# Destination pass of a graph layer on one core: float32 records, windows and one-hots in place of three bf16 words

**Profile.** How to read it: one execution, slowest core, us unless ns; L and a number is a source line. 1 busy time by engine, 2 the same in 40 slices (tenths; PEclk the granted TensorE clock), 3 DMA queues, 4 the chain that set the end, 5 groups by cost and what they waited for, 6 DMA issues and landing times.

```text
span 1619.7 us, 28924 instructions
## 1 busy us (share of the span) xinstructions
PE 880.8 (54%) x8466; PEld 635.9 (39%) x8466; DVE 995.8 (61%) x2746; ACT 552.6 (34%) x1726; POOL 848.1 (52%) x863
## 2 busy tenths in 40 slices
PE   0120145787888788888795113545455445455553
PEld 0010022555555555565574102433334333333442
DVE  9899944677777777778795113444455444444553
ACT  0300123444444444444451213333344333333430
POOL 4733175566656666666610755555566555555400
PEclk9985556899989989889998555555555555555555
DMA  1000012688777877777797114787688767887889
GB/s 42 0 0 0 15 39 57 159 224 225 206 199 201 218 211 209 206 205 214 215 256 225 27 31 100 180 203 176 161 184 195 174 165 178 201 189 180 190 204 205
DMA packets 486483, 253.92 MB, mean 157 GB/s; under 512 B 417657, under 2 KB 449373, under 8 KB 486323
## 3 DMA queue, kind: packets, MB, share of 16 engines
q1 hardware_dynamic: 376066, 157.65, 39.3%
q10 hardware_dynamic: 85168, 75.08, 15.4%
q0 software_dynamic: 25088, 19.32, 7.0%
HBM read 159.45 MB, written 92.43 MB: 156 GB/s over the span
## 4 chain that ended last, share of the span: by engine, by line
ACT 20%; ACTq 19%; another core or an unknown queue 18%; issue 16%; DVE 15%; PE 9%; DMA 2%; SPq 1%; POOL 1%; DVEq 0%; POOLq 0%
ACTq L680 10%; ACT hn L759 6%; ACT xa L665 4%; ACTq L712 3%; ACTq L686 3%; ACT rec L706 3%; ACT hid L693 2%; ACTq L673 2%; DVE ka L976 2%; DVE kb L976 2%; ACT rec L700 2%; DVE ka L977 2%; DVE kb L977 1%; PE p_m L1428 1%
## 5 line engine op out<-in xcount | busy, mean ns | idle before, releaser
L589 POOL DMA_INDIRECT xa<-node_table,gi x392 | 370.7, 946 | 340.8 <-ACT hn L759 142.5
L577 POOL DMA_INDIRECT xa<-in_edge_attr_dram,gi x392 | 402.0, 1026 | 266.7 <-issue 94.9
L759 ACT ACTIVATE hn<-xa,nmr,rstd 128x64 f32<-128x64 f32 x392 | 140.4, 428 | 340.9 <-issue 292.0
L1228 DVE RECIPROCAL rstd<-sd 128x4 f32<-128x4 f32 x98 | 17.5, 178 | 303.9 <-ACT sd L751 210.5
L700 ACT CAST rec<-p_m 128x256 bf16<-128x256 f32 x164 | 60.7, 370 | 292.7 <-remote 259.6
L1480 PE MATMUL p_g<-ident,hn 128*128 128x128 f32 x196 | 64.9, 431 | 156.1 <-ACT hn L759 94.8
L1125 DVE TENSOR_TENSOR_SCAN feats<-c_rows,feats,p_g 64x512 f32<-64x512 f32 x97 | 122.9, 1267 | 16.4 <-PE p_g L1412 8.2
L693 ACT ACTIVATE hid<-p_z,bias_z 128x512 f32<-128x512 f32 x98 | 113.1, 1154 | 53.9 <-issue 23.2
L1428 PE MATMUL p_m<-w_s,hid 128*128 128x64 f32 x784 | 121.2, 300 | 6.6 <-issue 6.5
L1127 DVE TENSOR_TENSOR_SCAN feats<-c_rows,feats,p_g 32x512 f32<-32x512 f32 x97 | 123.3, 1271 | 1.4
L1420 PE MATMUL p_z<-feats,w_s 96*128 96x512 f32 x196 | 119.5, 695 | 3.4 <-DVE feats L1127 2.6
(11 more groups left out here) (277 smaller groups left out, 1820.1 us busy)
## 6 DMA issues: line engine op xcount, KB each, us to landing
records<-rec ACTq DMA_DIRECT2D x196, 196.0 KB
win<-records SPq DMA_DIRECT2D x392, 85.8 KB
node_table<-dout SPq DMA_DIRECT2D x49, 512.0 KB
din<-node_table SPq DMA_DIRECT2D x49, 512.0 KB
out_dram<-dout SPq DMA_DIRECT2D x49, 512.0 KB
din<-in_x_dram SPq DMA_DIRECT2D x48, 512.0 KB
c_rows<-rows_src ACTq DMA_DIRECT2D x141, 128.0 KB
win<-records SPq DMA_DIRECT2D x392, 42.9 KB
```

Source lines behind the costliest of these rows:

```text
L577: g.indirect_dma_start(out=xa[n % XRING][:, t, 0:FE], out_offset=None, in_=edge_attr, in_offset=bass.IndirectOffsetOnAxis(ap=gi[0][:, BT * ...
L589: g.indirect_dma_start(out=xa[k % XRING][:, t, :], out_offset=None, in_=T, in_offset=bass.IndirectOffsetOnAxis(ap=gi[1][:, BT * n + t:BT * ...
L759: last = s.activation(hn[n % 2][:, t, :], xa[k % XRING][:, t, :], ACT.Relu, bias=nmr[n % 2][:, t:t + 1], scale=rstd[n % 2][:, t:t + 1])
```

**Starting point.**

| what | value |
|---|---|
| measured time, median of 3 (lowest, highest) | 1385.85 us (1384.37, 1390.17) |
| span of the profiled execution | 1619.7 us |
| stretch 1040 to 1520 us of it, in the destination pass | 72 blocks |
| busy in this stretch: PE, PEld, DVE, ACT, POOL | 240.02, 184.92, 229.00, 184.07, 271.29 us |
| mean granted TensorE clock in it | 0.51 |
| mean DMA share in it, rate | 0.78, 182 GB/s |
| one block's records, one block's eight windows | 196 KB, 8 x 42.9 KB |
| one block's dense rows read, and written | 256 KB each |

**Reference program.**

```python
batch0 = zeros((100000,), int32)
h = maximum(_layernorm(x), 0)                       # its result is not used by layer 0
# layer 0, by source node: sum, max, mean and count of the edges' 32 attributes
seg_sum, seg_max, cnt = segment_sum(edge_attr, src), segment_max(edge_attr, src), segment_sum(ones, src)
seg_mean = seg_sum / maximum(cnt, 1)
seg_max = where(cnt > 0, seg_max, 0)
h = relu(concatenate([seg_sum, seg_max, seg_mean, u[batch0]], axis=1) @ W1 + b1)
x = x + (h @ W2 + b2)
# layer 1, by destination node
h = maximum(_layernorm(x), 0)
agg = segment_sum(h[src], dst, num_segments=100000)
x = x + relu(agg @ W.T + b)
```

**Change tried.** In the destination pass the records keep 64 float32 values and the node (66 words, in the place of 98), copied from PSUM by one ScalarE copy. The two subtractions on VectorE and the copies of upper and middle words go. Windows and one-hots of this pass are float32 and lie in the memory of a setup tile; the one-hots come from one operation that adds the block's first node and compares with the record's node. TensorE makes one float32 product for a window in place of three bf16 products, eight for a block. The stages after the convolution come one block earlier. GpSimd presets the constant rows of the new windows and one-hots after its last gather of the source pass. Buffers of the setup are moved to make room (left out below). The source pass keeps its form.

```diff
--- before.py
+++ after.py
@@ -34,6 +34,8 @@
 KEY = 96
+REC1 = 66
+KEY1 = 64
 GROUPS = 800
@@ -54,10 +56,11 @@
 SRC_REC, SRC_WIN, SRC_HOT, SRC_EXP, SRC_ADD, SRC_PUT = 2, 5, 7, 8, 9, 11
-DST_TAKE, DST_CONV, DST_UP, DST_REC, DST_WIN, DST_HOT, DST_EXP, DST_ADD, DST_PUT = 2, 3, 4, 5, 9, 11, 12, 13, 15
+DST_TAKE, DST_CONV, DST_REC, DST_WIN, DST_HOT, DST_EXP, DST_ADD, DST_PUT = 2, 3, 4, 8, 10, 11, 12, 14
 assert BLOCKS % 2 == 0 and N <= BLOCKS * STEP and PAD % STEP == 0
...
 assert BT * REC <= DUMMY // P * D
+assert HRING * STEP + WRING * PER * REC1 <= SPAN * GROUPS // 2
@@ -69,7 +72,7 @@
     rows_dst = nc.dram_tensor("rows_dst", [1, POS], F32).ap()
-    recs = [nc.dram_tensor(f"records{s}", [(BLOCKS + 1) * BLK, REC], F32).ap() for s in range(2)]
+    recs = [nc.dram_tensor(f"records{s}", [(BLOCKS + 1) * BLK, width], F32).ap() for s, width in enumerate((REC, REC1))]
@@ -167,7 +169,9 @@
         in_group = sb("in_group", [P, SPAN], F16)
-        above = sb("above", [P, SPAN, GROUPS], F16)
+        shared = sb("shared", [P, SPAN * GROUPS], F16)
+        above = shared[:, :].rearrange("p (k g) -> p k g", g=GROUPS)
+        shared_f = shared[:, :].bitcast(F32)
         sign_out = sb("sign_out", [P, COLS])
@@ -184,11 +188,15 @@
         hid = [sb(f"hid{b_}", [P, BLK]) for b_ in range(2)]
+        dn_i, ds_i = hid[0][:, :].bitcast(I32), hid[1][:, :].bitcast(I32)
         rec = [sb(f"rec{b_}", [P, BT, REC]) for b_ in range(RRING)]
...
         rel = [sb(f"rel{b_}", [P, 8, 2], BF16) for b_ in range(2)]
-        oneh = [[sb(f"oneh{s}_{b_}", [P, *shape, UNIT], BF16) for b_ in range(HRING)] for s, shape in enumerate(((PER // 2, 3), (PER,)))]
+        oneh = [sb(f"oneh{b_}", [P, PER // 2, 3, UNIT], BF16) for b_ in range(HRING)]
+        hot1 = [shared_f[:, STEP * b_:STEP * (b_ + 1)].rearrange("p (s n) -> p s n", n=UNIT) for b_ in range(HRING)]
+        win1 = [shared_f[:, HRING * STEP + PER * REC1 * b_:HRING * STEP + PER * REC1 * (b_ + 1)].rearrange("p (s r) -> p s r", r=REC1) for b_ in range(WRING)]
+        rec1 = [t[:, :, :].rearrange("p t r -> p (t r)")[:, 0:BT * REC1].rearrange("p (t r) -> p t r", r=REC1) for t in rec]
         din = [sb(f"din{b_}", [P, 2, BLK]) for b_ in range(2)]
@@ -360,7 +370,7 @@
-                sp.dma_start(recs[s][BLOCKS * BLK:, :].rearrange("(p t) r -> p (t r)", t=BT), pad_rec[:, 0:BT * REC]).then_inc(s_tail, 16)
+                sp.dma_start(recs[s][BLOCKS * BLK:, :].rearrange("(p t) r -> p (t r)", t=BT), pad_rec[:, 0:BT * (REC, REC1)[s]]).then_inc(s_tail, 16)
             for t in (T, out):
@@ -389,7 +399,7 @@
                     else:
-                        sp.dma_start(win[g % WRING][0:WP, q, :], recs[side][bass.ds(at[q], WP), :]).then_inc(win_in[g % WRING], 16)
+                        sp.dma_start(win1[g % WRING][0:WP, q, :], recs[side][bass.ds(at[q], WP), :]).then_inc(win_in[g % WRING], 16)
@@ -425,6 +435,7 @@
             with sp.If(sp.value_load(fast[0:1, 0:1], min_val=0, max_val=1)):
+                sp.wait_ge(s_preset1, WRING)
                 for n in range(BLOCKS + DST_PUT + 2):
@@ -511,6 +522,8 @@
             link(g.tensor_copy(node_of[:, :], node_i16[:, :]))
+            link(g.iota(block_node[:, :].bitcast(I32), [[1, STEP]], base=0, channel_multiplier=0))
+            link(g.tensor_copy(block_node[:, :], block_node[:, :].bitcast(I32)))
             link(g.iota(base_i[:, :], [[UNIT, GROUPS]], base=0, channel_multiplier=0))
@@ -559,11 +572,9 @@
             pool.wait_ge(s_wts, 1)
-            for t in oneh[0]:
+            for t in oneh:
                 link(g.memset(t[96:P, :, :, :], 0.0))
                 link(g.tensor_copy(t[96:P, :, 0:2, :], mask[0][96:P, 0:1].unsqueeze(2).unsqueeze(3).to_broadcast([P - 96, PER // 2, 2, UNIT])))
-            for t in oneh[1]:
-                link(g.tensor_copy(t[96:P, :, :], mask[1][96:P, 0:1].unsqueeze(2).to_broadcast([P - 96, PER, UNIT])))
             for r, (t, w) in enumerate(zip(win, win_words)):
@@ -593,6 +604,16 @@
                 gather_attr(n)
+            for b_ in range(XRING):
+                pool.wait_ge(gathered[b_], 16 * BT * len(range(b_, BLOCKS, XRING)))
+            pool.wait_ge(s_base, 2)
+            for t in hot1:
+                link(g.tensor_copy(t[96:P, :, :], ident[96:P, P - 1:P].unsqueeze(2).to_broadcast([P - 96, PER, UNIT])))
+            for r, t in enumerate(win1):
+                link(g.memset(t[96:P, :, :], 0.0))
+                g.tensor_tensor(t[96:P, :, 0:D], b_bc[96:P, :].unsqueeze(1).to_broadcast([P - 96, PER, D]),
+                                ident[96:P, P - 1:P].unsqueeze(2).to_broadcast([P - 96, PER, D]), ALU.mult).then_inc(s_preset1, 1)
+                pool.wait_ge(s_preset1, r + 1)
             pool.wait_ge(s_fast, 1)
@@ -677,7 +698,7 @@
                 for q in range(PER // 2):
-                    s.dma_start(win[g % WRING][0:WP, PER // 2 + q, :], recs[1][bass.ds(at[q], WP), :]).then_inc(win_in[g % WRING], 16)
+                    s.dma_start(win1[g % WRING][0:WP, PER // 2 + q, :], recs[1][bass.ds(at[q], WP), :]).then_inc(win_in[g % WRING], 16)
@@ -705,11 +726,22 @@
-            def store_rec(side, n):
-                k = BLOCKS * side + n
-                act.wait_ge(middle_ok, k + 1)
-                act.wait_ge(lower_ok, k + 1)
-                s.dma_start(rec_rows(side, n), rec[k % RRING][:, :, :].rearrange("p t r -> p (t r)")).then_inc(rec_out[k % RRING], 16)
+            def store_rec(n):
+                act.wait_ge(middle_ok, n + 1)
+                act.wait_ge(lower_ok, n + 1)
+                s.dma_start(rec_rows(0, n), rec[n % RRING][:, :, :].rearrange("p t r -> p (t r)")).then_inc(rec_out[n % RRING], 16)
+
+            def convolved_record(n):
+                k = BLOCKS + n
+                act.wait_ge(m_ok, k + 1)
+                act.wait_ge(rec_out[k % RRING], 16 * (k // RRING))
+                s.copy(rec1[k % RRING][:, :, KEY1], rn[1][:, BT * n:BT * (n + 1)])
+                s.copy(rec1[k % RRING][:, :, 0:D], delta(k)).then_inc(copied, 1)
+
+            def store_convolved(n):
+                k = BLOCKS + n
+                act.wait_ge(copied, n + 1)
+                s.dma_start(rec_rows(1, n), rec1[k % RRING].rearrange("p t r -> p (t r)")).then_inc(rec_out[k % RRING], 16)
@@ -775,12 +807,10 @@
                         take_turned(n - DST_TAKE)
-                    if valid(n - DST_UP):
-                        upper(BLOCKS + n - DST_UP)
                     if valid(n - DST_REC):
-                        middle(1, n - DST_REC)
+                        convolved_record(n - DST_REC)
                     if valid(n - DST_REC):
-                        store_rec(1, n - DST_REC)
+                        store_convolved(n - DST_REC)
                     if valid(n - DST_WIN):
@@ -1137,30 +1167,32 @@
-            def relative(side, m):
-                k = BLOCKS * side + m
+            def relative(m):
+                k = m
                 dve.wait_ge(win_in[k % WRING], win_count(k))
-                if side == 1:
-                    v.tensor_tensor(rel[k % 2][0:WP, :, :], win[k % WRING][0:WP, :, KEY].unsqueeze(2).to_broadcast([WP, PER, 2]),
-                                    base_f[0:WP, PER * m:PER * (m + 1)].unsqueeze(2).to_broadcast([WP, PER, 2]), ALU.subtract).then_inc(rel_ok, 1)
-                    return
                 v.tensor_tensor(rel[k % 2][0:WP, :, :].rearrange("p (q a) i -> p q a i", a=2),
...
-            def onehots(side, m):
-                k = BLOCKS * side + m
+            def onehots1(m):
+                k = BLOCKS + m
+                if m >= HRING:
+                    dve.wait_ge(expanded, k - HRING + 1)
+                else:
+                    dve.wait_ge(s_preset1, WRING)
+                dve.wait_ge(win_in[k % WRING], win_count(k))
+                v.scalar_tensor_tensor(hot1[m % HRING][0:WP, :, :], block_node[0:WP, :].rearrange("p (s n) -> p s n", n=UNIT), float(STEP * m),
+                                       win1[k % WRING][0:WP, :, KEY1].unsqueeze(2).to_broadcast([WP, PER, UNIT]),
+                                       ALU.add, ALU.is_equal).then_inc(hot_ok, 1)
+
+            def onehots(m):
+                k = m
                 if m >= HRING:
...
                 dve.wait_ge(rel_ok, k + 1)
-                hot, near = oneh[side][m % HRING], rel[k % 2][0:WP, :, :].rearrange("p (q a) i -> p q a i", a=2)
+                hot, near = oneh[m % HRING], rel[k % 2][0:WP, :, :].rearrange("p (q a) i -> p q a i", a=2)
                 nodes, loads = node_of[0:WP, :].rearrange("p (n i) -> p n i", i=2), PER // 2
-                if side == 1:
-                    v.tensor_tensor(hot[0:WP, :, :].rearrange("p s (n i) -> p s n i", i=2),
-                                    nodes[:, 0:UNIT // 2, :].unsqueeze(1).to_broadcast([WP, PER, UNIT // 2, 2]),
-                                    rel[k % 2][0:WP, :, :].unsqueeze(2).to_broadcast([WP, PER, UNIT // 2, 2]), ALU.is_equal).then_inc(hot_ok, 1)
-                    return
```

(34 more changed lines are left out.)

**Estimate beforehand.** The prediction took ScalarE and its DMA issues to bound the destination pass. Savings of 27 us (copy), 4 us (fewer bytes) and 5 us (one stage fewer) sum to 36 us, from 1385.85 us to 1350 us, range 1300 to 1405.

**Effect.** Run time went down by 1.7%.

The changed kernel took 1361.26 us (median of 4, 1360.70 to 1364.21) against 1386.09 us (median of 4) before: a ratio of 0.9828, 95% interval 0.9802 to 0.9853, so 24 us faster, between 20 and 27 us.

The account below looks back on a forecast made before the run.

Parts of the forecast that it names:

- ScalarE bounds the pass: Destination pass: a block's chain of waits, 6.67 us in the profile, lies mostly on ScalarE and its DMA issues.
- A copy less, 27 us: ScalarE, destination pass: losing the middle word's 0.31 us copy saves 0.28 us a block, 27 us over 98 blocks.
- Fewer bytes, 4 us: Destination pass DMA: 14% fewer bytes in as many packets; fewer held-up issues save 0.04 us a block, 4 us.
- One stage fewer, 5 us: Destination pass: its pipeline having one stage fewer gives about 5 us.
- TensorE, 4.4 to 6.3 us a block: TensorE, destination pass: float32 products replace 1.44 us of bf16, making 4.4 us a block, or 6.3 at the low clock.
- the feared case: Destination pass: clock stays 0.5, TensorE is longest at 6.3 us a block, giving 1445 us; slower had chance 0.17.
- a busier TensorE may be granted more clock: TensorE, destination pass: more work may raise its granted clock above 0.5, and then it has room.
- VectorE is off the path: VectorE, destination pass: one-hots grow from 0.685 to about 1.1 us, but two 0.419 us subtractions go; not on the path.
- the gathers as fixed: GpSimd, destination pass: four gathers of 0.946 us make 3.8 us of a block, so GpSimd waits for ScalarE.

**Why the prediction was right, and where its sum was off.**

The measured cause: ScalarE's in-order list was the longest engine of the destination pass, and the change took the middle word's copy of 0.31 us from each block of it. With that copy alone left out of the old kernel (the sums then lack the middle word) the time fell from 1385 to 1372 us, 15 us by the ratio. With it alone put back into the new one the time rose from 1361 to 1378 us. The whole change made 24 us, 1386.1 to 1361.3 us, where 36 us and 1350 us were forecast, in a range of 1300 to 1405 us. The forecast gave 0.72 to "faster"; if the line between faster and same is drawn at 2%, the 1.7% measured is "same", which had 0.11.

Point by point:

- **ScalarE bounds the pass.** Right. In a second profile of the old kernel, whose span is the measured time, and in that of the new one the chain of waits stays on ScalarE for 420 us. Over the whole pass a block takes 5.72 us before and 5.55 us after.
- **A copy less, 27 us.** Right in kind, too large in size; this is the term that made the sum too high. It was worth 15 us and 17 us in the two tests. In the old kernel ScalarE without the copy waits for VectorE's lower word instead. In the new kernel the reading of the windows' starts takes up part of it: 0.58 us a block, where it took 0.44 us before the change, and 0.37 us with the copy put back. Why it stretches is open.
- **Fewer bytes, 4 us.** Not refuted. With records of 98 words put back, at the same packets, the DMA share rose from 0.85 to 0.94 and the time by 8 us, give or take some 5 us; in the profile the pass itself was 3.7 us longer.
- **One stage fewer, 5 us.** Agrees: with the stage put back 5.9 us slower by the medians, though the intervals touch, and 5.4 us of it in the end of the pass.
- **TensorE, 4.4 to 6.3 us a block.** A block's eight float32 products make sixteen records in the trace. They were estimated by scaling the source pass's time by the clock, at 4.4 us; a burst of sixteen took 3.64 us, and all of TensorE's work 5.05 us, under the block's 5.60. So the feared case, TensorE as the longest engine and 1445 us, did not come. The forecast that a busier TensorE may be granted more clock failed: busy for 90% of the stretch, it stayed at 0.50, the lower level. Two tests speak against TensorE as the limit. With half of its weight loads (every second window's own sum is left out) it lost 1.9 us of busy time a block, and the kernel became 7 us faster in all. With bf16 products added, which raised the mean clock to 0.74, the time did not move.
- **VectorE is off the path.** Wrong in one respect. It is off ScalarE's path, but its float32 one-hots take 1.225 us (estimated at 1.1, before 0.69), and a gather of GpSimd that starts during one waits for its end. The forecast took the gathers as fixed, and at 3.8 us a block it left out the 0.30 us before each of them. The mean gather rose from 969 to 1051 ns, and four gathers with these gaps from 5.1 to 5.4 us a block, close under ScalarE's 5.60. That did not cut off the gain in this kernel, but it took the room below it: with the record's copies moved from ScalarE to VectorE, 0.37 us a block, only 4 us came (1357.3 us), and the gathers filled the block at 5.58 us. With the one-hots then cut in four, the time fell to 1322.7 us.

By the times of the tests the three parts are 15 to 17, 8 and 6 us, some 30 us, against 24 measured; each carries some 5 us of uncertainty. The profiles put the parts closer, though each is one execution. From its first to its last block the pass became 16 us shorter; of that, putting the copy back costs 13 us and putting the bytes back 3 us. The end of the pass became 7 us shorter, and putting the stage back costs 5 us there. So the forecast's 31 us for copy and bytes came out as 16, and its 5 us for the stage as 5 to 7. The 12 us that the total of 36 was too high are about those of the copy's term, 27 us forecast against 13 to 17.

The 1619.7 us profile that the forecast was read from is of a slower execution than the measured ones (the DMA share was 0.78 in it and 0.92 in the second one). Its durations of single operations held; its block, 6.67 us, did not, and the busy shares read from it made ScalarE's neighbours look further away than they are. No gather was held up in it: all 392 took 0.94 to 0.96 us, and those that began during a one-hot began in its last 0.07 us.

**What to carry to other kernels.**

Where the chain of waits stays on one in-order engine, count what is taken from that engine's list, and expect less than its length: here 0.31 us gave 0.13 to 0.17. Before trusting such a gain, list the next engines' times per block in a profile whose span is the measured time; here three engines stood within 10% of each other. An operation on an engine with time to spare can still cost, by its length: cutting one 1.2 us VectorE operation into four of 0.42 us made GpSimd's gathers, and with them the kernel, faster.

**What the runs showed of the hardware.**

- A gather of GpSimd that started 0.17 us into a float32 VectorE operation with two inputs in SBUF took 1.87 us in place of 0.94 us; one that had started before the operation took 0.94 us. In the changed kernel 83 gathers began during such an operation and 80 were held up, each until 0.81 to 0.83 us after the operation's end; the other three began in its last 0.11 us. The longest gather of the pass was 1.47 us with bf16 one-hots of 0.69 us, 1.95 us with float32 ones of 1.22 us and 1.21 us with ones of 0.42 us. The excess of the mean gather over 944 ns was 148, 48 and 33 ns for one, two and four operations a block. From one to two it fell to a third while the operation's length fell to 0.56; from two to four it fell no faster than the length. The Trainium skill, SBUF — State Buffer, Who interferes with whom, says that a VectorE instruction with two SBUF inputs contends with a GpSimd instruction that reads SBUF; the trace agrees, for gathers whose row numbers lie in SBUF.
- VectorE's operation of two SBUF inputs in float32 took 1225, 690 and 421 ns for 1,024, 512 and 256 elements. The Trainium skill, VectorE: DVE Perf Modes, in the section on the TRN2 errata, gives (N + 151) / 0.96 ns for a float32 tensor_tensor add of N elements. That is 1224, 691 and 424 ns, and the trace agrees within 1%.
- TensorE was busy for 90% of 420 us with float32 products of 64 and 128 columns and was granted 0.50 throughout, 1.2 GHz. With two bf16 products of 512 columns added to a block, 81% busy, the mean was 0.74, and with half of the float32 weight loads taken away, 57% busy, it was 0.64. The Trainium skill, TensorE: Matmul & The Clock Gate, What's actually happening, says the gate follows how busy the engine has been; busy time as the profile shows it does not order these three runs.
- Six of a block's eight window loads issued by SyncE made the kernel 37 us slower than four. SyncE's queue then waited for others for 7 of 420 us, in place of 106, while the DMA share was 0.80, below the 0.85 of four and four: the issuing engine's list was a limit beside the DMA engines. Five made it 21 us slower, and there it still waited for 52 us; what cost the time is not shown.
